# The first scan's sum over states, carried by adding DMAs in seven of its eight rounds

## The chip, the cores and the metric

The kernel runs as one program on 1 core of one Trainium2 chip. The core has a matrix engine (TensorE, PE in the profile), a vector engine (VectorE, DVE), an activation engine (ScalarE, ACT), a general engine (GpSimd, POOL) and a queue engine (SyncE, SP), and 16 DMA engines. The metric is the device time of one execution in microseconds; the kernel before takes 1863.68 us (median of 3 runs, 1863.4 to 1864.88).

## The reference

Four sequences of 512 tokens of width 512 go through two layers. Layer 0 adds a selective state-space block and a quantized feed-forward block; layer 1 adds a cross attention and a mixture of experts. The change lies in the state-space block, for the first sequence:

```python
A = -jnp.exp(A_log)
def step(state, xs):
    d_t, B_t, C_t, u_t = xs
    dA = jnp.exp(d_t[..., None] * A)
    state = state * dA + (d_t * u_t)[..., None] * B_t[:, None, :]
    y_t = jnp.einsum('ben,bn->be', state, C_t)
    return (state, y_t)
y = y + D[None, :, None] * u
y = y * jax.nn.silu(z)
```

There are 512 channels, 512 steps and 16 states. For each state n the kernel forms delta*u*B_n, scans it along time with the decay exp(delta*A_n), multiplies by C_n and sums the 16 products onto D*u.

## The kernel before

Every engine has a program of its own, written out by hand; semaphores alone order the engines against each other. Each engine executes its program in order.

The channels lie on 128 partitions in 4 chunks (EC), so one state's data is a tile of 128x2048 f32, 1 MB. The states go in pairs: eight rounds (TC = 8) of two states, i = 0 and i = 1 (GH = 2). In the first scan the work shares its time with the packing of the feed-forward weights into signs (`ternary` on DVE, `w_turned` on PE, `w_out` on ACT) and with the key projections of the attention (`first_k`, `first_sums` on PE; `first_out`, `first_sums_out` on ACT; stores by SP). Later scans lie beside the attention and are not touched.

In a round of the first scan DVE runs `times_b` (du times B, into `hb[i]`), then `scans` (four scans of 128x512 over `hb[i]`) for each of the two states, then `times_c` for both, and then, in rounds 0 to 5, `ternary` for the weights two rounds on. ACT makes the decays `dA[i]` one round ahead. The product with C of state 0 goes into the tile `xc`, that of state 1 stays in place in `hb[1]` (`hc_first`, line 215).

PE sums: `y_sum` waits for the product (`hc_done`) and multiplies it by the identity into four PSUM banks, `y_first`, one for each chunk, which were started with D*u. Its end raises `y_added`, for which DVE waits before it writes `hb[1]` or `xc` again. After the eighth round `gate_y` on DVE takes y from the four banks, times silu(z), into `u`; PE then transposes `u` (`scan_end`) and the first turn of the feed-forward block begins.

GpSimd has almost no work in this stretch: one power of 128x80 (`key_rms`), the diagonals for the next convolution after the last products, and the `rstd` of the layer norm behind the gate. SP loads the broadcast B and C of the round after next when both products of a round are done (`bc_load`), the next weights into `stage`, and the key weights, and stores keys.

Of the kernel before, what the change touches and what calls it, by code (L numbers as in the profile page):

```python
# [16 lines left out]
ALU = mybir.AluOpType  # L17
# [12 lines left out]
EC = DI // P  # L30
# [3 lines left out]
GH = 2  # L34
# [29 lines left out]
FIRST_SCAN = 0  # L64
TC = 8
# [42 lines left out]
def program(nc, t):  # L108
    ctx = ExitStack()
    with ctx:  # L110
        def sb(name, shape, dt=F32):
            return ctx.enter_context(nc.sbuf_tensor(name, shape, dt))

        def sem(name):
            return ctx.enter_context(nc.semaphore(name))
# [9 lines left out]
        ident = sb("ident", [P, P])  # L125
# [37 lines left out]
        def part(at, w):  # L163
            return arena[:, at:at + EC * w].rearrange("p (e w) -> p e w", e=EC)
        u = part(0, L)
# [49 lines left out]
        hc_first = [xc[:], hb[1]]  # L215
# [100 lines left out]
        y_first = [ps[0], ps[1], po, pd]  # L316
# [34 lines left out]
        ud_done = sem("ud_done")  # L351
# [2 lines left out]
        scan_done = [sem("scan_done0"), sem("scan_done1")]  # L354
        hc_done = [sem("hc_done0"), sem("hc_done1")]
        y_added = sem("y_added")
        sz_done = sem("sz_done")
        yz_done = sem("yz_done")
        ln_step = sem("ln_step")
# [90 lines left out]
        def k_at(U, groups, kind, j):  # L450

            use = K_OFF[kind] + j
            return use % 2, U * K_HALF + groups * PP_HALF + use // 2 + 1
# [345 lines left out]
        def _(pool):  # L799
# [23 lines left out]
            def rstd(kind, call):  # L823
                pool.wait_ge(ln_step, 10 * call + 9)
                nc.gpsimd.tensor_tensor(ln_r[:, kind], ln_ve[:, kind], minus_half[:, 0:NT], ALU.pow).then_inc(ln_pow, 1)
# [7 lines left out]
            def key_rms(end, groups, cols):  # L833

                for h in range(GH):
                    bank, n = k_at(end - 1, groups, "SS", h)
                    pool.wait_ge(pp_drained[bank], n + 1)
                dst, src = cols(rms_k), cols(ssv_k)
                half = minus_half[:, 0:1].rearrange("p (o n) -> p o n", o=1).broadcast_to(tuple(src.shape))
                nc.gpsimd.tensor_tensor(dst, src, half, ALU.pow).then_inc(rms_k_done, 1)  # L840

            def first_columns(b0, b1):
                def cols(t):
                    return t[:].rearrange("p (b n) -> p b n", b=B)[:, b0:b1, 0:G_FIRST * GH * NT]
                return cols
# [10 lines left out]
                return cols  # L856

            rstd(0, 0)
            key_rms(G_FIRST * 2, 0, first_columns(1, 3))
            def turn(b, off, scan):  # L860
                if scan:
                    diagonals(b + 1)
                rstd(1, 3 * b + 1)
                if b == 0:
                    key_rms(U_FIRST, 0, first_columns(0, 1))
                _, full, _, n = at(turn_of(b, off), ("F1", NT - 1), HG - 1)
                pool.wait_ge(full, n)
                nc.gpsimd.memset(v_ones, 1.0).then_inc(ones_set, 1)
                key_rms(units_after(b) - 1, b * NG, turn_columns(b))
                rstd(2, 3 * b + 2)  # L870

                def expert_load(e):

                    for dst, name in ((m_up[:, :, :, 0], "m_w1T"), (m_up[:, :, :, 1], "m_w3T"), (m_w2, "m_w2T")):
                        src = dram[name].rearrange("e (c p) m -> e p c m", p=P)
                        nc.gpsimd.dma_start(dst[:, e], src[e]).then_inc(mw_in, 16)

                def group(g):
                    G = b * NG + g
                    row_rms(G)  # L880
                    if is_first(g):
                        key_rms(units_after(b), b * NG, late_columns(b))
                        if not scan:
                            for i in range(2, 4):
                                _, full, _, n = at(turn_of(B - 1, OFF_LAST), ("POST", 0), i)
                                pool.wait_ge(full, n)
                            nc.gpsimd.dma_start(s_w1, dram["s_w1T"].rearrange("(c p) m -> p c m", p=P)).then_inc(mw_in, 16)
                        rstd(0 if scan else 3, 3 * b + 3)
                        if not scan:
                            rstd(3, 3 * b + 4)  # L890
                            rstd(3, 3 * b + 5)
                    if not scan:
                        expert_load(g)
                for_groups(pool, group)
# [542 lines left out]
        def _(dve):  # L1437
# [61 lines left out]
            def times_b(s, g, i):  # L1499
                bc_i, in_, n = bc_of(s, g, i)  # L1500
                dve.wait_ge(in_, n)
                if s is FIRST_SCAN:
                    g = g[0] * 2 + g[1]
                if s is FIRST_SCAN and i == 0:
                    dve.wait_ge(hc_done[i], g + 1)
                else:
                    dve.wait_ge(y_added, s * DS + g * GH + i + 1)
                V.tensor_tensor(hb[i], du, bc_i[:, 0:1, :].broadcast_to((P, EC, L)), ALU.mult).then_inc(dbu_done[i], 1)  # L1508
# [9 lines left out]
            def times_c(s, g, i):  # L1518
                bc_i, _, _ = bc_of(s, g, i)
                dst = hb[i]  # L1520
                if s is FIRST_SCAN:
                    g = g[0] * 2 + g[1]
                    dst = hc_first[i]
                    if i == 0:
                        dve.wait_ge(y_added, g * GH + 1)
                dve.wait_ge(scan_done[i], 4 * (s * NG + g) + 8)
                V.tensor_tensor(dst, hb[i], bc_i[:, 1:2, :].broadcast_to((P, EC, L)), ALU.mult).then_inc(hc_done[i], 1)  # L1527

# [53 lines left out]
            def gate_y(s):  # L1582

                dve.wait_ge(sz_done, 4 * s + 4)
                dve.wait_ge(y_added, DS * s + DS + 2)
                for e in range(EC):
                    y = y_first[e][:] if s is FIRST_SCAN else u[:, e]
                    V.tensor_tensor(u[:, e], y, (dA[0] if s else sz_first)[:, e], ALU.mult).then_inc(yz_done, 1)
# [40 lines left out]
            for r in range(TC):  # L1629
                for i in range(GH):  # L1630
                    times_b(FIRST_SCAN, (r // 2, r % 2), i)
                    scans(0, r, i)
                for i in range(GH):
                    times_c(FIRST_SCAN, (r // 2, r % 2), i)
                if r + 2 < TC:
                    ternary((r + 2) // 2, r % 2, 1 if r + 2 < HG else 2)
            for i in range(2):
                dve.wait_ge(stage_used[i], TC // 2)
            gate_y(0)

            def turn(b, off, scan):
# [336 lines left out]
        def _(pe):  # L1978
            def mm(out, lhsT, rhs, first, last, **kw):
                return nc.tensor.matmul(out, lhsT, rhs, start=first, stop=last, **kw)  # L1980
# [47 lines left out]
            def scan_end(s, turn_):  # L2028
                pe.wait_ge(yz_done, EC * s + EC)
                for k in range(NT):  # L2030
# [2 lines left out]
                        m = nc.tensor.transpose(bank[:, e * P:(e + 1) * P], u[:, e, k * P:(k + 1) * P], ident[:])  # L2033
                    m.then_inc(full, 1)

            def y_sum(g, i):

                pe.wait_ge(hc_done[i], g + 2)
                for e in range(EC):
                    m = mm(y_first[e][:], ident[:], hc_first[i][:, e], False, True, skip_group_check=True)  # L2040
                m.then_inc(y_added, 1)
# [68 lines left out]
            def first_k(n, h):  # L2110
                k_turned(n, 0, min(n // G_FIRST + 1, B - 1), h)

            def first_sums(n, h):
                k_sums(n, 0, k_sq_first, h)
# [6 lines left out]
            tern(1, range(4))  # L2121
            for h in range(GH):
                first_k(1, h)
            pe.wait_ge(ud_done, EC)
            for e in range(EC):
                mm(y_first[e][:], ident[:], u[:, e], True, True)
            for h in range(GH):
                first_sums(1, h)
            for r in range(TC):
                units = round_units(r)  # L2130
                if r == 0:
                    y_sum(r, 0)
                for h in range(GH):
                    first_k(units[0], h)
                if r:
                    y_sum(r, 0)
                first_sums(units[0], 0)
                y_sum(r, 1)
                first_sums(units[0], 1)
                for n in units[1:]:  # L2140
                    for h in range(GH):
                        first_k(n, h)
                if r + 2 < TC:
                    tern(r + 2, range(0, 2))
                for n in units[1:]:
                    first_sums(n, 0)
                if r + 2 < TC:
                    tern(r + 2, range(2, 4))
                for n in units[1:]:
                    first_sums(n, 1)  # L2150
# [410 lines left out]
            e = expert_values(pe_tbl[0:1, 0, :])  # L2561
            for j in range(NB):
# [3 lines left out]
                if j == NB // 2 - 1:  # L2566
                    e = e + expert_values(pe_tbl[0:1, 1, :])
# [76 lines left out]
```

## Time and profile before

| | |
|---|---|
| time, median of 3 | 1863.68 us |
| span of the profiled execution | 1866.0 us |
| PE, DVE, ACT, POOL busy | 1779.9, 1206.6, 1086.9, 258.6 us |
| first scan's rounds on DVE | 48.08 to 212.23 us |
| gate of the first scan on DVE | from 220.70 us |

The span runs from the first to the last instruction of one profiled execution. Shares over the whole span hide that the stages have different limits: over the span PE is busy 95% and DVE 65%, in the first scan DVE is the fuller one. The stretches below are read in time from the span's start. In the timeline a matmul of f32 appears as two MATMUL rows, so a `y_sum` of four matmuls is eight rows there.

### The profile page before, as it was taken

To read this page: it belongs to the slowest core of one execution; us is meant where nothing else is said; L and a number is where in the kernel's file an instruction comes from. 1 tells how busy PE (TensorE), PEld (TensorE's weight loads), DVE (VectorE), ACT (ScalarE), POOL (GpSimd) and SP (SyncE) were. 2 spreads that over 40 slices of the span, in tenths; PEclk is the share of its full clock that TensorE was granted. 3 is DMA by queue.
4 is the path that set the end of the run, shared out by engine and by line. 5 is a ranking of instruction groups with operands and counts; after the bars stand their busy time and mean duration, and the time that the engine had idled before them with its cause. 6 is when DMAs were issued, how large, how long until landed. Compare 5 with 4: busy or idle time off the path is not lost.

```text
span 1866.0 us, 26239 instructions
## 1 busy us (share of the span) xinstructions
PE 1779.9 (95%) x8434; PEld 1139.2 (61%) x8434; DVE 1206.6 (65%) x1549; ACT 1086.9 (58%) x2450; POOL 258.6 (14%) x250
## 2 busy tenths in 40 slices
PE   8899999999999999999999999998899999988998
PEld 4455545767765476767645676775457767644553
DVE  6999778977785798777678977776442010114542
ACT  5767458766754785666657765664445545445450
POOL 0002011100100020000101100010031101105570
PEclk9999999999999999999999999999899999998999
DMA  7355312333221232323122233323134342401535
GB/s 228 100 170 160 111 42 68 96 86 100 79 84 63 63 97 85 84 80 106 57 86 69 80 90 83 91 79 119 46 130 85 70 87 67 85 26 68 153 122 178
DMA packets 112891, 176.03 MB, mean 94 GB/s; under 512 B 11936, under 2 KB 64416, under 8 KB 112304
## 3 DMA queue, kind: packets, MB, share of 16 engines
q1 hardware_dynamic: 97776, 157.20, 27.9%
q0 software_dynamic: 14224, 16.28, 4.2%
q10 hardware_dynamic: 816, 1.57, 0.3%
q8 instruction: 45, 0.74, 0.2%
q14 instruction: 30, 0.25, 0.0%
HBM read 146.29 MB, written 35.02 MB: 97 GB/s over the span
## 4 chain that ended last, share of the span: by engine, by line
PE 80%; DVE 9%; ACT 6%; issue 3%; POOL 1%; ACTq 0%; DVEq 0%; POOLq 0%
PE ps L1980 28%; PE pp L1980 18%; PE px L1980 17%; PE pd L1980 6%; PE po L1980 5%; DVE arena L1516 3%; DVE arena L1508 2%; PE pp L2336 1%; ACT hbuf L1277 1%; PE pd L2307 1%; PE po L2307 1%; DVE arena L1527 1%; DVE fsc L1680 1%; PE ps L2176 1%; POOL xg_dram L903 0%
## 5 line engine op out<-in xcount | busy, mean ns | idle before, releaser
L1516 DVE TENSOR_TENSOR_SCAN arena<-arena 128x512 f32<-128x512 f32 x256 | 292.3, 1204 | 0.7
L1277 ACT ACTIVATE hbuf<-ps,shift,rms_k 128x512 f32<-128x512 f32 x256 | 198.5, 777 | 123.3 <-PE ps L1980 115.7
L1980 PE MATMUL ps<-qkT_rows 128*128 128x512 f32 x512 | 250.7, 601 | 6.7 <-ACT hbuf L1277 2.8
L1980 PE MATMUL pp<-wq,xnT 128*128 128x256 f32 x1024 | 231.2, 379 | 2.9 <-issue 2.9
L1980 PEld LDWEIGHTS pp<-wq,xnT 128*128 128x128 f32 x1024 | 189.9, 190 | 26.9 <-ACT xnT L1232 3.6
L831 POOL TENSOR_TENSOR rms<-ssv,minus_half 128x4 f32<-128x4 f32 x64 | 79.6, 1244 | 860.3 <-ACT ssv L1253 860.3
L1016 ACT ACTIVATE arena<-arena,a_neg 128x512 f32<-128x512 f32 x256 | 163.7, 722 | 0.0
L1980 PEld LDWEIGHTS po<-v_ext,hbuf 128*128 128x128 f32 x768 | 105.9, 191 | 61.2 <-issue 61.2
L1980 PEld LDWEIGHTS ps<-qkT_rows 128*128 128x128 f32 x512 | 82.2, 190 | 83.6 <-ACT hbuf L1277 58.2
L1508 DVE TENSOR_TENSOR arena<-arena,bc 128x2048 f32<-128x2048 f32 x56 | 126.3, 2287 | 6.7 <-issue 5.6
L1735 DVE TENSOR_TENSOR xc<-xc,px 128x512 f32<-128x512 f32 x64 | 43.4, 677 | 134.2 <-PE px L1980 134.2
L1980 PE MATMUL px<-wo,oT 128*128 128x512 f32 x256 | 121.8, 596 | 6.0 <-issue 6.0
L1527 DVE TENSOR_TENSOR arena<-arena,bc 128x2048 f32<-128x2048 f32 x52 | 118.7, 2282 | 0.0
L1271 ACT ACTIVATE qkT_rows<-pp 128x512 f32<-128x512 f32 x64 | 37.9, 597 | 137.4 <-PE pp L2336 137.4
L1980 PE MATMUL ps<-wo,oT 128*128 128x512 f32 x256 | 115.7, 592 | 0.0
L1980 PE MATMUL ps<-wv,ctx_att 128*128 128x256 f32 x512 | 115.7, 379 | 0.0
L1534 DVE TENSOR_TENSOR arena<-arena 128x2048 f32<-128x2048 f32 x48 | 110.0, 2292 | 5.2 <-ACT arena L1008 1.8
L1980 PE MATMUL pd<-v_ext,hbuf 128*128 128x129 f32 x768 | 106.7, 275 | 0.0
L1980 PE MATMUL po<-v_ext,hbuf 128*128 128x129 f32 x768 | 106.5, 275 | 0.0
L1980 PEld LDWEIGHTS ps<-wv,ctx_att 128*128 128x128 f32 x512 | 97.3, 190 | 13.2
L1980 PE MATMUL px<-v_ext,hbuf 128*128 128x129 f32 x512 | 99.0, 275 | 0.0
L1980 PE MATMUL pp<-ctx_att,wk 128*128 128x512 f32 x200 | 96.5, 625 | 1.0 <-issue 0.7
(341 smaller groups left out, 3027.0 us busy)
## 6 DMA issues: line engine op xcount, KB each, us to landing
bc<-bc_dram SPq DMA_DIRECT2D x56, 512.0 KB, 5.5
wo<-in_Wo SPq DMA_DIRECT2D x32, 512.0 KB, 3.6
wq<-in_Wq SPq DMA_DIRECT2D x32, 512.0 KB, 3.6
qkT_rows<-kt_dram SPq DMA_DIRECT2D x32, 512.0 KB, 4.5
hbuf<-in_w SPq DMA_DIRECT2D x8, 1024.0 KB, 9.4
wv<-in_Wv SPq DMA_DIRECT2D x32, 256.0 KB, 2.9
wk<-in_Wk SPq DMA_DIRECT2D x25, 256.0 KB, 3.0
kt_dram<-xnT SPq DMA_DIRECT2D x12, 512.0 KB, 3.3
```

Source lines behind the costliest of these rows:

```text
L831: nc.gpsimd.tensor_tensor(rms[:, j], ssv[:, j], half, ALU.pow).then_inc(rms_done, 1)
L1016: nc.scalar.activation(dA[i][:, e], delta[:, e], ACT.Exp, scale=a_neg[:, e, bass.ds(g * GH + i, 1)]).then_inc(exp_done[i], 1)
L1271: nc.scalar.activation(qT[:, h], pp[bank][:], ACT.Copy).then_inc(pp_drained[bank], 1)
L1277: nc.scalar.activation(pT[:, h, k], ps[s_use % 2][:], ACT.Exp, bias=shift[:, 0:1], scale=rms_k[:, bass.ds(G * (GH * NT) + (h * NT + k), 1) ...
L1508: V.tensor_tensor(hb[i], du, bc_i[:, 0:1, :].broadcast_to((P, EC, L)), ALU.mult).then_inc(dbu_done[i], 1)
L1516: V.tensor_tensor_scan(hb[i][:, e], dA[i][:, e], hb[i][:, e], 0.0, ALU.mult, ALU.add).then_inc(scan_done[i], 1)
L1527: V.tensor_tensor(dst, hb[i], bc_i[:, 1:2, :].broadcast_to((P, EC, L)), ALU.mult).then_inc(hc_done[i], 1)
L1534: V.tensor_tensor(u, u, hb[i], ALU.add).then_inc(y_added, 1)
L1680: V.tensor_reduce(fsc[:, 1, 0, k:k + 1], hbuf[:, k % 2], AX.X, ALU.max, apply_absolute_value=True).then_inc(hq_step, 1)
L1735: V.tensor_tensor(xc[:, k], xc[:, k], px[bank][:], ALU.add).then_inc(px_drained[bank], 1)
L1980: return nc.tensor.matmul(out, lhsT, rhs, start=first, stop=last, **kw)
L2307: m = nc.tensor.transpose(o_bank[h][:, k * P:(k + 1) * P], o_rows[:, h, k], ident[:])
```

## The change

The sum over states leaves PE for seven rounds. GpSimd issues, for each product of rounds 0 to 6, a DMA of 1 MB that adds it onto `u` in SBUF, which already holds D*u. Each of these 14 DMAs waits for its product and for the DMA before it to have landed (`y_moved`), since all add onto the same bytes. They stand in GpSimd's program ahead of `key_rms`. In round 7 PE starts the four banks from `u` (`y_start`, which waits for all 14) and adds the two last products as before. DVE now runs the product with C of state 0 between the two states' scans, and waits for `y_moved` instead of `y_added` before it writes over `xc` and `hb[1]`.

```diff
+            def product_added(g, i):
+                if g == i == 0:
+                    pool.wait_ge(ud_done, EC)
+                else:
+                    pool.wait_ge(y_moved, 16 * (g * GH + i))
+                pool.wait_ge(hc_done[i], g + 2)
+                nc.gpsimd.dma_start(u, hc_first[i], accum_op=ALU.add).then_inc(y_moved, 16)
+            for g in range(TC - 1):
+                for i in range(GH):
+                    product_added(g, i)
             key_rms(G_FIRST * 2, 0, first_columns(1, 3))
...
                 if s is FIRST_SCAN and i == 0:
                     dve.wait_ge(hc_done[i], g + 1)
+                elif s is FIRST_SCAN:
+                    if g:
+                        dve.wait_ge(y_moved, 16 * g * GH)
...
-                    if i == 0:
-                        dve.wait_ge(y_added, g * GH + 1)
+                    if i == 0 and g:
+                        dve.wait_ge(y_moved, 16 * (g * GH - 1))
...
                 for i in range(GH):
                     times_b(FIRST_SCAN, (r // 2, r % 2), i)
                     scans(0, r, i)
-                for i in range(GH):
                     times_c(FIRST_SCAN, (r // 2, r % 2), i)
...
+            dve.sem_inc(y_added, (TC - 1) * GH)
             gate_y(0)
...
+            def y_start():
+                pe.wait_ge(y_moved, 16 * (TC - 1) * GH)
+                for e in range(EC):
+                    mm(y_first[e][:], ident[:], u[:, e], True, True)
...
             for r in range(TC):
                 units = round_units(r)
-                if r == 0:
+                for h in range(GH):
+                    first_k(units[0], h)
+                if r == TC - 1:
+                    y_start()
                     y_sum(r, 0)
                 for h in range(GH):
-                    first_k(units[0], h)
-                if r:
-                    y_sum(r, 0)
-                first_sums(units[0], 0)
-                y_sum(r, 1)
-                first_sums(units[0], 1)
+                    first_sums(units[0], h)
+                if r == TC - 1:
+                    y_sum(r, 1)
```

The order of DVE in round 1, before (L1508 is `times_b`, L1516 a scan, L1527 `times_c`; `xnT` holds the odd rounds' B and C, `arena` the tiles `hb`):

```order
L1508 TENSOR_TENSOR arena<-arena,xnT 128x2048 [waits signs_done,hc_done0,bc_odd_in0]
L1516 SCALAR_TENSOR_TENSOR arena<-arena 128x512 [waits exp_done0,dbu_done0]
L1516 SCALAR_TENSOR_TENSOR arena<-arena 128x512 [waits exp_done0] x3
L1508 TENSOR_TENSOR arena<-arena,xnT 128x2048 [waits y_added,bc_odd_in1]
L1516 SCALAR_TENSOR_TENSOR arena<-arena 128x512 [waits exp_done1,dbu_done1]
L1516 SCALAR_TENSOR_TENSOR arena<-arena 128x512 [waits exp_done1] x3
L1527 TENSOR_TENSOR xc<-arena,xnT 128x2048 [waits scan_done0,y_added]
L1527 TENSOR_TENSOR arena<-arena,xnT 128x2048 [waits scan_done1]
```

And the same round in the changed kernel (L1525 is `times_b`, L1533 a scan, L1544 `times_c`):

```order
L1525 TENSOR_TENSOR arena<-arena,xnT 128x2048 [waits signs_done,hc_done0,bc_odd_in0]
L1533 SCALAR_TENSOR_TENSOR arena<-arena 128x512 [waits exp_done0,dbu_done0]
L1533 SCALAR_TENSOR_TENSOR arena<-arena 128x512 [waits exp_done0] x3
L1544 TENSOR_TENSOR xc<-arena,xnT 128x2048 [waits scan_done0,y_moved]
L1525 TENSOR_TENSOR arena<-arena,xnT 128x2048 [waits y_moved,bc_odd_in1]
L1533 SCALAR_TENSOR_TENSOR arena<-arena 128x512 [waits exp_done1,dbu_done1]
L1533 SCALAR_TENSOR_TENSOR arena<-arena 128x512 [waits exp_done1] x3
L1544 TENSOR_TENSOR arena<-arena,xnT 128x2048 [waits scan_done1]
```

The product of state 0 has moved ahead of state 1, so each `times_c` now stands right behind the scans that it reads; two waits have changed their semaphore.

The order of PE at the end of round 7, before, up to the transposes behind the gate (`ps`, `po`, `pd` hold `y_first`; `ones,dsum` are `first_sums`):

```order
L1980 MATMUL ps<-xc,ident 128x512 [waits hc_done0]
L1980 MATMUL ps<-xc,ident 128x512
L1980 MATMUL po<-xc,ident 128x512
L1980 MATMUL pd<-xc,ident 128x512
L1980 MATMUL pp<-ones,dsum 128x1 [waits k_squares,pp_drained0]
L1980 MATMUL pp<-ones,dsum 128x1 x3
L1980 MATMUL ps<-arena,ident 128x512 [waits hc_done1]
L1980 MATMUL ps<-arena,ident 128x512
L1980 MATMUL po<-arena,ident 128x512
L1980 MATMUL pd<-arena,ident 128x512
```

And in the changed kernel, from `y_start` to the first row of the last `y_sum`:

```order
L1997 MATMUL ps<-arena,ident 128x512 [waits y_moved]
L1997 MATMUL ps<-arena,ident 128x512
L1997 MATMUL po<-arena,ident 128x512
L1997 MATMUL pd<-arena,ident 128x512
L1997 MATMUL ps<-xc,ident 128x512 [waits hc_done0]
L1997 MATMUL ps<-xc,ident 128x512
L1997 MATMUL po<-xc,ident 128x512
L1997 MATMUL pd<-xc,ident 128x512
L1997 MATMUL pp<-ones,dsum 128x1 [waits k_squares,pp_drained0]
L1997 MATMUL pp<-ones,dsum 128x1 x3
L1997 MATMUL pp<-ones,dsum 128x1 [waits k_squares,pp_drained1]
L1997 MATMUL ps<-arena,ident 128x512 [waits hc_done1]
```

Four matmuls from `u`, with a wait for all adding DMAs, have come in ahead of the last round's sums; both `first_sums` stand ahead of the last `y_sum`.

The order of GpSimd behind the first layer norm, in the changed kernel (the first three and the last of the 14 DMAs; of before the same rows without the DMAs):

```order
L826 TENSOR_TENSOR ln_r<-ln_ve,minus_half 128x4 [waits ln_step,const_set]
L868 DMA arena<-xc 128x2048 [waits hc_done0,ud_done]
L868 DMA arena<-arena 128x2048 [waits hc_done1,y_moved]
L868 DMA arena<-xc 128x2048 [waits hc_done0,y_moved]
L868 DMA arena<-arena 128x2048 [waits hc_done1,y_moved]
L841 TENSOR_TENSOR rms_k<-ssv_k,minus_half 128x2x40 [waits pp_drained1,pp_drained0]
L816 TENSOR_TENSOR bc<-ident,conv_w 128x1024 [waits hc_done1,hc_done0]
L826 TENSOR_TENSOR ln_r<-ln_ve,minus_half 128x4 [waits ln_step]
```

The power of 128x80, the diagonals and the next `rstd` now stand behind 14 DMAs.

## Rows read from the trace of the kernel before

**Rows 1.** The page: its first line, the span

```profile
span 1866.0 us, 26239 instructions
```

**Rows 2.** Stretches: busy PE, PEld, DVE, ACT, POOL (rows); PE clock, DMA share, GB/s

```profile
134.00:155.00 21.00, 19.60 (x98) 11.43 (x97) 20.67 (x16) 14.68 (x28) 0.00 (x0) 1.00 0.60 172
176.00:194.00 18.00, 16.60 (x86) 9.56 (x85) 17.76 (x12) 11.30 (x23) 0.00 (x0) 1.00 0.41 120
212.20:220.70 8.50, 8.50 (x30) 4.42 (x28) 0.03 (x2) 1.60 (x4) 1.90 (x1) 1.00 0.53 173
```

**Rows 3.** DVE's timeline, rounds 0 to 7: start, us, operation, idle before

```profile
61.68 2.27 DVE L1527 TENSOR_TENSOR xc<-arena,bc 128x2048 f32<-128x2048 f32 x1
...
83.55 2.27 DVE L1527 TENSOR_TENSOR xc<-arena,xnT 128x2048 f32<-128x2048 f32 x1
...
133.95 2.29 DVE L1508 TENSOR_TENSOR arena<-arena,bc 128x2048 f32<-128x2048 f32 x1 [0.21 <-DVE v_ext L1476]
136.28 4.57 DVE L1516 TENSOR_TENSOR_SCAN arena<-arena 128x512 f32<-128x512 f32 x4
...
143.07 4.57 DVE L1516 TENSOR_TENSOR_SCAN arena<-arena 128x512 f32<-128x512 f32 x4
147.56 2.27 DVE L1527 TENSOR_TENSOR xc<-arena,bc 128x2048 f32<-128x2048 f32 x1
...
152.32 1.29 DVE L1475 TENSOR_SCALAR qkT_rows<-hbuf,w_inv 128x2048 bf16<-128x2048 f32 x1
...
189.77 2.27 DVE L1527 TENSOR_TENSOR xc<-arena,bc 128x2048 f32<-128x2048 f32 x1
...
207.75 2.27 DVE L1527 TENSOR_TENSOR xc<-arena,xnT 128x2048 f32<-128x2048 f32 x1
209.94 2.29 DVE L1527 TENSOR_TENSOR arena<-arena,xnT 128x2048 f32<-128x2048 f32 x1
220.70 1.29 DVE L1588 TENSOR_TENSOR arena<-ps,hbuf 128x512 f32<-128x512 f32 x2 [8.47 <-PE pd L1980]
```

**Rows 4.** PE's timeline at the end of the first scan

```profile
200.77 3.68 PE L1980 MATMUL pp<-ctx_att,wk 128*128 128x512 f32 x8
...
207.43 5.37 PE L1980 MATMUL pp<-ctx_att,wk 128*128 128x512 f32 x8 [0.67 <-issue]
...
216.88 1.96 PE L1980 MATMUL ps<-arena,ident 128*128 128x512 f32 x4
...
220.40 0.95 PE L1980 MATMUL pp<-ones,dsum 128*128 128x1 f32 x8
```

**Rows 5.** Stretches of 1 us, PE alone: busy, clock, DMA share, GB/s

```profile
102.00:103.00 1.00, 1.00 (x15) 1.00 1.06 424
47.00:48.00 1.00, 0.00 (x0) 0.70 0.21 84
50.00:51.00 1.00, 0.52 (x6) 0.50 0.00 0
54.00:55.00 1.00, 1.00 (x4) 0.89 0.00 0
```

**Rows 6.** DMA issues of the whole span: KB each, us to landing

```profile
wq<-in_Wq SPq DMA_DIRECT2D x32, 512.0 KB, 3.6
xs<-in_x SPq DMA_DIRECT2D x4, 1024.0 KB, 6.8
arena<-in_s_w1T POOLq DMA_DIRECT2D x1, 512.0 KB, 5.1
```

**Rows 7.** DMA issues in the rounds, 48 to 212 us

```profile
hbuf<-in_w SPq DMA_DIRECT2D x4, 1024.0 KB, 12.0
```

**Rows 8.** GpSimd's timeline in and behind the first scan

```profile
159.14 13.45 POOL L840 TENSOR_TENSOR rms_k<-ssv_k,minus_half 128x80 f32<-128x80 f32 x1 [121.92 <-ACT ssv_k L1079]
230.50 1.01 POOL L825 TENSOR_TENSOR ln_r<-ln_ve,minus_half 128x4 f32<-128x4 f32 x1 [16.23 <-DVE ln_ve L1545]
```

More of the change, by code:

```diff
@@ L356, in program @@
         y_added = sem("y_added")
+        y_moved = sem("y_moved")
         sz_done = sem("sz_done")
@@ L2123, in _ @@
                 first_k(1, h)
-            pe.wait_ge(ud_done, EC)
-            for e in range(EC):
-                mm(y_first[e][:], ident[:], u[:, e], True, True)
             for h in range(GH):
```

## The prediction

> **What bounds the kernel now.** I read the span first [rows 1], then the busy time by stretch through the first scan [rows 2], then DVE's own timeline there [rows 3]. In the round at 134 to 155 us DVE is busy 20.67 of 21 us, PE 19.60 and ACT 14.68: DVE sets the pace of the rounds, PE is close behind, at full clock. The reader is to see in DVE's rows that nothing waits inside a round: each operation starts where the last ends, and the one idle time shown there is 0.21 us. The exception stands at the end: DVE's last product starts at 209.94 and takes 2.29, so it ends at 212.23, but the gate starts at 220.70, with 8.47 us idle, put down to PE. In the same stretch PE is busy 8.50 of 8.50 us [rows 2]: rounds 6 and 7 have no weights to pack, DVE runs them faster than PE can, and PE ends late. This tail of 8.47 us is all that a faster PE can win in the first scan; inside the rounds PE is not what DVE waits for.
>
> **The change part by part.** *PE's sums.* The last `y_sum` is eight rows that start at 216.88; the work after it starts at 220.40, so it takes 3.52 us at full clock [rows 4]. Fourteen of sixteen go: 49 us of PE's work. `y_start` (the same four matmuls, 3.5 us) is moved from before round 0 into round 7. None of it shortens the rounds, where DVE is the bound; it shortens the tail. PE then no longer lags: when the last product is there it has only `y_sum` to run, 3.5 us at full clock.
>
> The clock is the question. With PE idle at 47 to 48 us the granted clock was 0.70 in that stretch, 0.50 at 50 to 51, half of which PE worked again, and 0.89 at 54 to 55 [rows 5]; the levels are 2.4 and 1.2 GHz (1.00 and 0.50), and the low one held for about 3.6 us of the new work. Eight key matmuls that met the low level in the tail took 5.37 us against 3.68 [rows 4]. With 7 us less work in a round PE will idle ahead of the last product, so I let the last `y_sum` run 3.6 us at half rate (4 of its 8 rows) and the rest at full: 5.3 us. Should `y_start` be held up by the last add, PE stays busy instead and the full clock comes with it, but then `y_start`, `y_sum` and the key sums (3.5 + 3.5 + 1.9 us) reach past the last product, which again ends about 5.3 us behind it. With 0.3 us for the two handovers the new tail is 5.6 us: a gain of 8.5 - 5.6 = 2.9 us. The bounds are 4.7 us (3.5 us at full clock) and 1.2 us (7.0 us at half).
>
> *DVE's order.* An operation that needs the one before it starts 0.04 us after its end (133.95 + 2.29 = 136.24, next at 136.28); one that does not starts 0.08 us ahead of it (143.07 + 4.57 = 147.64, next at 147.56) [rows 3]. Each round gets two more such dependences, scans to product: 2 x 0.12 x 8 rounds = 1.9 us lost, all of it on the path.
>
> *The adds.* No row of before adds by DMA, so I bound it. A plain 512 KB load takes 3.6 us from SP's queue, 5.1 us from GpSimd's, 1 MB takes 6.8 us from SP's [rows 6]. The highest rate in a stretch is 424 GB/s [rows 5], at which 512 KB take 1.24 us; so a GpSimd DMA has 5.1 - 1.24 = 3.9 us that do not grow with size. Low end, if the read of the destination is free: 3.9 + 2.5 = 6.4 us. High end, if each further 512 KB costs the 3.2 us between 3.6 and 6.8 and both operands must be read (2 MB): 5.1 + 3 x 3.2 = 14.7 us. I take the fixed part of the GpSimd row and two reads at the highest rate: 3.9 + 4.9 = 8.8 us, since the add has to read `u` as well.
>
> The Trainium skill (DMA: Bandwidth & Descriptors, section on the anatomy of a SWDGE DMA) fits such a DMA with about 2.0 us plus bytes over 436e3 per us. That would be 4.4 us for a plain 1 MB, against 6.8 us in this trace's rows from another queue [rows 6]; with two reads it gives 6.8 us for an add, and with it every add would be hidden and the time would be the 1862.7 of the hidden case below. The row decides for me.
>
> Two adds a round follow each other strictly, so a round cannot be shorter than both. They meet other traffic: 172 GB/s over 21 us is 3.6 MB [rows 2], 8.5 us at 424 GB/s; with the broadcasts and weights of the fuller rounds I take 9.1. The adds hold the DMA engines 2 x 4.9 = 9.8 us of about 21, 46%, so some 4.2 us of the other traffic falls on them: 17.6 + 4.2 = 21.8 us a pair. In round 6 it is 120 GB/s over 18 us, 2.2 MB or 5.1 us, of which 54% gives 2.8: 20.4 us.
>
> DVE's room for a pair is from one state-0 product to the next, plus the 0.24 us of its new order: 83.55 - 61.68 + 0.24 = 22.1 us in rounds 0 and 1, (189.77 - 147.56)/2 + 0.24 = 21.3 in rounds 2 to 5 (both from rounds 4 and 5), and 207.75 - 189.77 + 0.24 = 18.2 from round 6 to 7 [rows 3]. So rounds 0 and 1 hide their pairs, four rounds wait 0.5 us each and round 6 waits 2.2 us: 4.2 us. The wait stands before `times_b` of state 1; behind it queue the scans, the product and the weights' signs, and for those wait PE's packing and SP's broadcast loads, so each wait shifts the whole stage.
>
> *Other queues.* GpSimd's power of 13.45 us [rows 8] moves from 159 us to behind the last add's issue, about 204 us, and ends near 219, the diagonals (1.90 us [rows 2]) near 221; its next urgent work, the `rstd` at 230.50 [rows 8], has 9 us of cover. If the last add is issued over 9 us late, each further microsecond is paid. SP's and ACT's programs are unchanged, and PE reaches their banks earlier, not later.
>
> *The sum.* -2.9 + 1.9 + 4.2 = +3.2 us. The working is in the profiled execution, 1866.0 us, which is 2.3 us (0.12%) above the median of the runs; a difference carries over: 1863.7 + 3.2 = 1867 us.
>
> **The rivals.** *Adds hidden.* If an add takes at most about 8.5 us with its collisions as above, no round waits, and -2.9 + 1.9 = -1.0: 1862.7, between 1861 (full clock in the tail) and 1864.4 (half). For it: 6.4 us is possible by the rows. Against: it needs the second read nearly free. *Adds far slower than a round: the other side.* Place: the wait before `times_b` of state 1 in every round; price: pair minus room; it decides from about 9 us for one add. The four loads of 1 MB inside the rounds took 12.0 us, collisions included [rows 7]; with GpSimd's 5.1 - 3.6 = 1.5 us more, 13.5 each, a pair takes 27 us: 2 x 4.9 + 4 x 5.7 + 8.8 = 41 us, so 1863.7 - 1.0 + 41 = 1904. At the high end, 14.7 us and the collisions on top, it would be about 1949. For it: the adds are the traffic with the most bytes to read, and the DMA share is 0.60 already [rows 2]. Against: these loads come from HBM in bursts beside others. *GpSimd held off by the signs.* Behind each round's second product DVE starts the two sign operations, 1.29 us each from f32 to bf16 [rows 3], in just the time in which GpSimd is to write that add's descriptors. If it cannot while they run, the pair grows by some 2.4 us in rounds 2 to 5 and 3.3 us in rounds 0 and 1, where eight smaller ones stand: 2 x 3.0 + 4 x 2.9 + 2.2 = 19.8 us of waits, 1863.7 - 1.0 + 19.8 = 1883. The Trainium skill (SBUF — State Buffer, section Who interferes with whom) states such a lock for VectorE's two-port modes; no run here shows it yet.
>
> **How the numbers follow.** A difference below 0.2% (3.7 us) can't be told from no change here. My forecast, pairs about as long as a round (time 1862 to 1875), has 0.38: 0.20 within 0.2%, 0.18 slower. Hidden has 0.30: 0.20 within, 0.10 faster, since the clock and the second half of the tail may give more than I count. Far slower has 0.22, held off 0.10, both slower. Together: faster 0.10, same 0.40, slower 0.50. The range of 1861 to 1900 leaves out the better part of faster and the upper half of far slower, under 0.2.
>
> **What would show it.** The landing time of the adds: 8.8 us alone, 10 to 12 beside other loads. DVE's waits before `times_b` of state 1: none in rounds 0 and 1, about half a microsecond after, 2 us in round 7. A gap of about 0.12 us more ahead of each product. The gate 5 to 6 us behind the last product, with a granted clock of 0.5 ahead of it. GpSimd's power starting after 200 us and its `rstd` not late. The forecast is wrong if the adds land in under 8 or over 10 us on average, or if PE still lags at the gate by 8 us.

## The result and the profile after

The changed kernel takes 1897.97 us (median of 4 runs, 1897.46 to 1899.87): 34.3 us more than before, ratio 1.0181 with an interval of 1.0166 to 1.0195. It is slower, by 1.8%. My point was 1867 us, +3.2 us; the measured loss is ten times that. The time lies within the range of 1861 to 1900, but near its upper end and by another way than the one I had called likeliest.

The span of the profiled execution is 30.1 us longer (the execution profiled before was a long one, so this is 4 us less than the medians differ). The whole of it is there by the gate of the first scan (251.47 us, before 220.70, +30.8); what follows is as long as before. So only the rounds and their tail, the time from DVE's last product to the gate, have to be explained.

The page of after, its first line:

```profile
span 1896.1 us, 26041 instructions
```

The rounds by stretch, with the columns of [rows 2] (busy PE, PEld, DVE, ACT, POOL; PE clock, DMA share, GB/s):

```profile
134.00:155.00 21.00, 5.45 (x13) 2.59 (x13) 16.83 (x12) 5.71 (x11) 2.56 (x2) 0.59 0.87 221
155.00:176.00 21.00, 9.49 (x74) 6.96 (x72) 15.89 (x14) 13.36 (x25) 0.86 (x1) 0.78 0.86 245
176.00:194.00 18.00, 14.27 (x81) 9.09 (x81) 13.02 (x11) 11.11 (x21) 1.72 (x2) 0.87 0.86 206
```

The last column but one is the main reading. The share of the DMA engines, 0.60 and 0.41 in [rows 2], is now 0.86 to 0.87. PE, which was relieved of sums, is not only less busy (5.45 of 21 us): it stands still for most of the first stretch, with the granted clock at 0.59 on the mean. And DVE, which waited for 0.21 us at most inside a round [rows 3], is busy 16.83 of 21. Its operations themselves are as long as before (2.29 us for a product, 4.57 for four scans; 2.27 to 2.29 and 4.57 in [rows 3]), so DVE loses its time between them and not inside them.

What DVE waits for from 48 to 252 us (instruction, what it waited for: us in total, times, longest):

```profile
DVE arena L1605 <- PE pd L1997: 17.1, 1, 17.1
DVE w_scale L1483 <- ACT qk_rows L1053: 8.0, 2, 4.6
DVE arena L1525 <- DMA arena<-arena: 4.7, 3, 2.4
DVE arena L1525 <- DMA xnT<-bc_dram: 3.9, 1, 3.9
DVE arena L1525 <- DMA bc<-bc_dram: 1.2, 1, 1.2
DVE arena L1533 <- ACT arena L1030: 0.9, 1, 0.9
```

And PE in the same stretch, its two waits on DMAs; below them its only one before, from 48 to 222 us:

```profile
PE pp L1997 <- DMA wk<-in_Wk: 40.6, 5, 15.6
PE pp L1997 <- DMA ctx_att<-in_ctxT: 12.3, 2, 11.9
```
```profile
PE pp L1980 <- DMA ctx_att<-in_ctxT: 0.4, 1, 0.4
```

The account closes to 0.7 us. DVE's last product ends at 234.42 us, 22.2 later than before. The rows from `w_scale` to L1533 give 18.7, and the dependences of DVE's new order 2.75 (measured below); 0.7 is left. The tail is 17.1 us instead of the 8.5 of [rows 3], +8.6. Of the 30.8 us, only 4.7 are DVE waiting for an adding DMA.

Two timelines show the tail, DVE's (start, us, operation, idle before) and PE's:

```profile
232.13 2.29 DVE L1544 TENSOR_TENSOR arena<-arena,xnT 128x2048 f32<-128x2048 f32 x1
251.47 1.29 DVE L1605 TENSOR_TENSOR arena<-ps,hbuf 128x512 f32<-128x512 f32 x2 [17.06 <-PE pd L1997]
```

```profile
223.55 6.05 PE L1997 MATMUL pp<-ctx_att,wk 128*128 128x512 f32 x8 [4.84 <-DMA wk<-in_Wk]
...
232.67 6.61 PE L1997 MATMUL pp<-ctx_att,wk 128*128 128x512 f32 x8 [0.72 <-issue]
239.12 1.88 PE L1997 MATMUL ps<-arena,ident 128*128 128x512 f32 x4
...
247.69 1.96 PE L1997 MATMUL ps<-arena,ident 128*128 128x512 f32 x4
```

When the last product is there, at 234.42, PE is still in its last key unit (the eight rows of `first_k` matmuls that read one load of key weights). It began late, since the unit ahead of it had waited for its load (the row of 223.55), and it runs mostly at half rate: 6.61 us for the eight rows that take 3.68 in [rows 4]. `y_start` (239.12), both sums and the key sums all follow it.

The chain of waits through this stretch (start, us, what) names the loads. Between them stand PE's key units:

```profile
84.09 9.03 DMA wk<-in_Wk
...
108.61 9.35 DMA wk<-in_Wk
...
132.17 17.75 DMA wk<-in_Wk
...
163.94 13.76 DMA ctx_att<-in_ctxT
...
191.05 8.46 DMA wk<-in_Wk
...
216.43 7.03 DMA wk<-in_Wk
```

These are 256 KB of key weights (512 KB for the context), issued by SP as before. Their place in the kernel is tight: one buffer, `wk`, is loaded again when a key unit has read it, and the next unit waits for it. The DMA view of 48 to 250 us (KB each, median us to landing; the first row a queue with its packets, MB and share of the engines):

```profile
q0 software_dynamic: 2016, 14.68, 36.0%
...
arena<-xc POOLq DMA_DIRECT2D x7, 1024.0 KB, 7.8
arena<-arena POOLq DMA_DIRECT2D x7, 1024.0 KB, 11.2
kt_dram<-wq SPq DMA_DIRECT2D x8, 512.0 KB, 8.7
hbuf<-in_w SPq DMA_DIRECT2D x4, 1024.0 KB, 15.2
wk<-in_Wk SPq DMA_DIRECT2D x15, 256.0 KB, 3.1
```

Two rows of the same view before, from 48 to 220 us:

```profile
kt_dram<-wq SPq DMA_DIRECT2D x8, 512.0 KB, 3.8
wk<-in_Wk SPq DMA_DIRECT2D x15, 256.0 KB, 2.9
```

The queue's row is the adds: 36.0% of 202 us over 14 of them is 5.2 us of all engines each. Much of the other traffic lands later: the weights in 15.2 us instead of 12.0 [rows 7], the stores of the keys in 8.7 instead of 3.8. The median of `wk` hides its loss (3.1, before 2.9): PE waits for five of its fifteen loads, and the slowest took 17.7 us (before 7.9).

### The profile page after: what moved, and what is told of

It reads as the page before. It is cut to its first block, busy times and chain, and to the rows that moved or that the text cites. A ratio compares the mean times of both kernels' runs of the same rounds, so it can differ in the third digit from the quotient of the medians.

```text
span 1896.1 us, 26041 instructions
## 1 busy us (share of the span) xinstructions
PE 1754.6 (93%) x8322; PEld 1129.7 (60%) x8322; DVE 1208.5 (64%) x1549; ACT 1086.0 (57%) x2450; POOL 270.8 (14%) x264
## 4 chain that ended last, share of the span: by engine, by line
PE 83%; ACT 7%; DMA 4%; DVE 3%; issue 2%; POOL 1%; SPq 0%; ACTq 0%; DVEq 0%; POOLq 0%
PE ps L1997 28%; PE pp L1997 21%; PE px L1997 18%; PE pd L1997 6%; PE po L1997 5%; DMA wk<-in_Wk 3%; PE pp L2356 1%; ACT hbuf L1291 1%; DMA ctx_att<-in_ctxT 1%; ACT arena L1030 1%; PE pd L2327 1%; PE po L2327 1%; DVE fsc L1697 1%; PE ps L2196 1%; POOL xg_dram L917 0%
## 5 line engine op out<-in xcount | busy, mean ns | idle before, releaser
L1533 DVE TENSOR_TENSOR_SCAN arena<-arena 128x512 f32<-128x512 f32 x256 | 292.2, 1204 | 1.7 <-ACT arena L1030 0.9
L1997 PE MATMUL pp<-ctx_att,wk 128*128 128x512 f32 x200 | 116.3, 733 | 54.3 <-DMA wk<-in_Wk 40.6
L1525 DVE TENSOR_TENSOR arena<-arena,bc 128x2048 f32<-128x2048 f32 x56 | 126.4, 2288 | 10.1 <-issue 5.6
L1544 DVE TENSOR_TENSOR arena<-arena,bc 128x2048 f32<-128x2048 f32 x52 | 118.7, 2283 | 0.1
L1997 PEld LDWEIGHTS pp<-ctx_att,wk 128*128 128x128 f32 x200 | 46.1, 241 | 107.9 <-issue 94.6
## 6 DMA issues: line engine op xcount, KB each, us to landing
arena<-arena POOLq DMA_DIRECT2D x7, 1024.0 KB, 11.2
```

The source lines that it names most:

```text
L1533: V.tensor_tensor_scan(hb[i][:, e], dA[i][:, e], hb[i][:, e], 0.0, ALU.mult, ALU.add).then_inc(scan_done[i], 1)
```

## The experiments

The theory (A, where letters stand in an expectation): the adds fill the DMA engines, and SP's loads, which PE waits for, land late; DVE and the gate follow PE. Its rivals: the lower clock of a PE with less to do (B); the loads' place in SP's queue rather than the room in the engines; the size of the packets (P); and the adds' own price on DVE's path. Eleven kernels ran, in three groups with runs of the kernel before beside each; the ratios are to those.

**No adds.** `u` gets no products in rounds 0 to 6, so y is short of them; orders and waits stay.

```diff
-nc.gpsimd.dma_start(u, hc_first[i], accum_op=ALU.add).then_inc(y_moved, 16)
+pool.sem_inc(y_moved, 16)
```

> The changed kernel without its 14 adding DMAs: GpSimd raises their semaphore by itself, so y lacks the products of rounds 0 to 6; DVE's order and PE's relief stay. Theory A (the adds' traffic makes the key-weight loads of SP's queue land late, PE waits for them, and through PE the weights' signs and the gate come late): the waits for the key weights go, the gate comes 5 to 6 us behind the last product, time 1861 to 1864. Rival B (PE without its sums idles, falls to the low clock and runs the key projections late by itself, whatever the DMAs do): the key matmuls still take 5 to 6.6 us for eight rows, PE is late at the gate, time 1880 or more.

Measured: 1868.06 us (1861 to 1864 expected), 1.0007 (0.9994 to 1.0021): no change beside its own runs of the kernel before. All the loss goes with the adds. Its PE and DVE from 134 us, the waits of PE from 48 to 262, DVE's last product with the gate, and PE at the end:

```profile
134.00:155.00 21.00, 13.23 (x79) 8.45 (x77) 20.15 (x17) 14.65 (x27) 0.00 (x0) 0.83 0.58 193
```
```profile
PE pp L1997 <- DMA wk<-in_Wk: 12.6, 3, 5.8
```
```profile
213.48 2.29 DVE L1544 TENSOR_TENSOR arena<-arena,xnT 128x2048 f32<-128x2048 f32 x1
222.39 1.29 DVE L1605 TENSOR_TENSOR arena<-ps,hbuf 128x512 f32<-128x512 f32 x2 [6.62 <-PE pd L1997]
```
```profile
204.06 6.14 PE L1997 MATMUL pp<-ctx_att,wk 128*128 128x512 f32 x8
210.03 1.88 PE L1997 MATMUL ps<-arena,ident 128*128 128x512 f32 x4
```

B falls: PE has as little to do as in the changed kernel, its clock is 0.83 in this stretch, and nothing is lost, since DVE stays at 20.15 of 21. The waits for key weights did not go, as I had expected; 12.6 us are left, since PE comes to the loads sooner (they land in 2.9 us in the median, as before). An early PE's waits are harmless; those of a late PE cost. And the tail is 6.6 us though no add can hold it up: the key unit meets the low clock (6.14 us), then `y_start` and the sums follow.

**Plain copies in place of adds.** The same DMAs without the second read; each overwrites `u`, so that of D*u and the 14 products only the last product is left in y.

```diff
-nc.gpsimd.dma_start(u, hc_first[i], accum_op=ALU.add).then_inc(y_moved, 16)
+nc.gpsimd.dma_start(u, hc_first[i]).then_inc(y_moved, 16)
```

> The 14 DMAs copy the product over u instead of adding it (y is wrong), same bytes written, one read instead of two. If the second read is what loads the engines (theory A, first form): landing near 6.5 us, key weights land a few us late at most, time 1864 to 1872. If an add costs the engines no more than a copy (theory A, second form): landing times of 8 and 11 us as in the changed kernel and 1890 to 1898. Rival B expects 1895 too, since PE's work is the same.

Measured: 1878.29 us, 1.0054 (1.0035 to 1.0073), between the two forms that were expected. From its DMA view, 48 to 250 us:

```profile
q0 software_dynamic: 2016, 14.68, 18.6%
```

That is 2.7 us of all engines for a copy (18.6% of 202 us over 14) against 5.2 for an add, 1.9 times. PE waits 26.0 us for key weights, the tail is 11.8. With half the engine time about three tenths of the loss are left (0.54 of 1.81%; by the medians 13 of 34 us). The Trainium skill (Collectives: The Full Stack, Part 3, on why ReduceScatter is half of AllGather) says that the add of a ReduceScatter reads two sources for each chunk where an AllGather's copy reads one; 1.9 agrees.

**Order alone.** The kernel before with each product behind its scans.

```diff
                 for i in range(GH):
                     times_b(FIRST_SCAN, (r // 2, r % 2), i)
                     scans(0, r, i)
-                for i in range(GH):
                     times_c(FIRST_SCAN, (r // 2, r % 2), i)
```

> The kernel before with one edit: each state's product with C directly behind its scans. My sum's term: two more dependences of 0.12 us a round, 1.9 us on DVE's path by the gate unless the tail in which PE lags takes it up. Expected 1863.7 to 1865.6; below 1863.5 would say that the earlier product helps PE in the last round.

Measured: 1867.95 us (1863.7 to 1865.6 expected), 1.0009 (0.9998 to 1.0019): no change beside its own runs of the kernel before. DVE's last product there, and the gate:

```profile
212.68 2.29 DVE L1527 TENSOR_TENSOR arena<-arena,xnT 128x2048 f32<-128x2048 f32 x1
221.01 1.29 DVE L1588 TENSOR_TENSOR arena<-ps,hbuf 128x512 f32<-128x512 f32 x2 [6.04 <-PE pd L1979]
```

The product ends 2.75 us later than before, 0.34 us a round where I had 0.24; but the gate starts only 0.3 later, since PE had been late there anyway.

**Key loads from another queue.** The changed kernel, with the first scan's loads of key weights and context issued by ACT instead of SP.

```diff
-                k_dma(n, G, 0, k_stage_first[n % 2], n + 1 - U_FIRST + G_FIRST if ...
+                k_dma(n, G, 0, k_stage_first[n % 2], None)
...
+                    act.dma_start(wk[:], src[:, :, g * GW:(g + 1) * GW]).then_inc(wk_in, 16)
```

> The changed kernel with the first scan's key-weight and context loads issued from ACT's queue when ACT sees the second bank of keys, so that they no longer stand behind the broadcast and weight loads in SP's queue. Theory A in its queue form (the loads are late because they stand behind 2 MB in one queue that the adds slow): key weights land in 4 to 6 us, PE waits little, time 1868 to 1878. Its bandwidth form (the DMA engines are full, whatever the queue): they land 8 us and more after issue, time above 1888. Rival B: 1890 or more.

Measured: 1903.82 us, 1.0197 (1.0179 to 1.0214). PE's wait on them:

```profile
PE pp L2005 <- DMA wk<-in_Wk: 49.8, 5, 17.7
```

Out of SP's queue they land no sooner: 4.5 us from issue in the median and 20.3 at most, against 3.1 and 17.7, and 49.8 us of waits instead of 40.6. The place in the queue falls as the cause. The Trainium skill (DMA: Bandwidth & Descriptors, Issuing engines are not separate DMA queues) says that whichever engine issues, the DMAs run on the same 16 engines and interleave; these rows agree.

**Each add in four.** One DMA for each chunk, so that a row is 2 KB and not 8.

```diff
-nc.gpsimd.dma_start(u, hc_first[i], accum_op=ALU.add).then_inc(y_moved, 16)
+for e in range(EC):
+    nc.gpsimd.dma_start(u[:, e], hc_first[i][:, e], accum_op=ALU.add).then_inc(y_moved, 16)
...
```

> The changed kernel with each adding DMA cut into four, one for each channel chunk, so that its rows are 2 KB instead of 8 KB; same bytes, four issues of 0.85 us each on GpSimd. Theory P (the 256 KB key-weight loads, in rows of 1 KB, are late because the DMA engines take turns by row and an add's row of 8 KB is eight times as long): key weights land in 5 us or so, PE's wait for them falls from 40.6 to under 15 us, time 1868 to 1882. Theory Q (the engines have too many bytes to move, rows do not matter): the waits stay above 30 us and the time is 1890 to 1905.

Measured: 1897.84 us, 1.018 (1.0163 to 1.0197), the changed kernel's time. P falls as a way to win: PE still waits 33.5 us for key weights. The four held the engines longer than the one (42.9% of 202 us over 14 MB is 6.2 us each), so what shorter rows do at equal load is not shown. What moved is where the time shows:

```profile
DVE arena L1526 <- DMA arena<-arena: 29.8, 6, 6.6
```

**A second buffer for the key weights.** The changed kernel, with `wk_b` and each load one unit earlier.

```diff
+        wk_b = sb("wk_b", [P, CC, GW])
...
-                    pe.wait_ge(wk_in, n * 16 + 16)
+                    pe.wait_ge(wk_b_in if n % 2 else wk_in, 16 * (n // 2 + 1))
+                    w = (wk_b if n % 2 else wk)[:, :, :]
```

> The changed kernel with a second buffer for the key weights of the first scan, so that each is loaded one unit (some 11 us) earlier; same traffic. If PE's wait for these loads is the way by which the adds cost time (theory A): that wait falls from 40.6 to under 10 us, the weights' signs no longer wait for ACT (8.0 us), what stays is the adds' own 4.7 us, the late broadcasts and the two context loads: time 1872 to 1884. If the wait is only one face of full DMA engines: another load takes its place and the time stays above 1890.

Measured: 1880.32 us, 1.0077 (1.006 to 1.0094). Of its waits:

```profile
DVE arena L1536 <- DMA arena<-arena: 16.0, 2, 11.5
DVE arena L1616 <- PE pd L2008: 7.3, 1, 7.3
```

PE waits for no key weights any more, and 17.6 us are back, about half. The tail is short (7.3). Now DVE waits for the adds, 16.0 us. As I read it, the 4.7 us of the changed kernel were small because other waits had already made its rounds longer; take those away and the next one stands there.

**The traffic alone.** The kernel before in DVE's new order, with the 14 adds issued beside PE's sums; what they add up in `u` is overwritten unread. DVE waits for PE's sums as before and for the adds too.

```diff
+                pool.wait_ge(hc_done[i], g + 2)
+                nc.gpsimd.dma_start(u, hc_first[i], accum_op=ALU.add).then_inc(y_moved, 16)
...
```

> The kernel before with DVE's new order and the 14 adding DMAs beside PE's sums, which stay as before and alone give y; the sum in u is overwritten unread by the gate. Theory A: the traffic by itself delays the key weights, and PE has 49 us of sums more to run than the changed kernel, so 1890 to 1910. Rival B (PE's idle time and low clock in the changed kernel are the cause): PE is busy and at full clock, 1864 to 1872.

Measured: 1900.42 us, 1.0184 (1.0167 to 1.0201). One stretch and DVE's waits:

```profile
134.00:155.00 21.00, 20.12 (x96) 11.61 (x94) 18.57 (x15) 14.49 (x26) 1.71 (x2) 0.92 0.96 249
```
```profile
DVE arena L1524 <- DMA arena<-arena: 19.4, 4, 13.4
DVE w_scale L1483 <- ACT qk_rows L1053: 5.6, 1, 5.6
```

Nothing was taken off PE, in the stretch shown it is busy 20.12 of 21 at a clock of 0.92, and the loss is the same. The cause is the traffic, not the emptier PE. Which wait shows it differs: PE waits for no key weights here, against what I had expected, though 11.3 us for a context (from 179 us, its clock then 0.67 from 176 to 194); most of the loss is DVE's own wait for the adds.

**Half the adds.** Only state 0's products by DMA (7 adds); state 1's stay on PE.

```diff
-                for i in range(GH):
-                    product_added(g, i)
+                product_added(g, 0)
...
```

> Half the dose: only state 0's product of rounds 0 to 6 goes by adding DMA (7 adds); state 1's stays on PE, and u joins in round 7. Theory A: each round has one add of 4.9 us of the engines beside 3.6 MB of loads and they fit, key weights land at most a few us late, time 1865 to 1874. If one add a round is enough to make a key load late (round robin by row): 1878 to 1886.

Measured: 1875.75 us, 1.0063 (1.0046 to 1.008), between the two forecasts (up to 1874, from 1878). The adds hide, DVE waits for none; the tail is 10.4 us and `w_scale` waits 5.1.

**Half the adds and two buffers.**

> The changed kernel with only the first state's products of rounds 0 to 6 by adding DMAs (7 adds; the second state's on PE) and with a second key-weight buffer whose load goes out one unit earlier. Theory, the loads behind PE are what full DMA engines delay: each of the two edits took some 18 to 22 us off alone (1880.3 and 1875.8), and what each leaves is not the same wait, so together 1866 to 1870 us, no PE wait on key weights, under 3 us of DVE waiting on adds. Rival, the adds cost by themselves (their dependences, their landing) whatever the loads do: the time stays at the 1876 of the half adds alone.

Measured: 1868.56 us, 1.0028 (1.0016 to 1.0041), within the forecast. The two gains don't add up: alone they are 17.6 and 22.2 us, together more than the whole loss, and here 29.4. There is no PE wait on key weights, and the adds land in 13.0 us without DVE or PE waiting for them. Even so it doesn't win, and its last row says why:

```profile
225.60 1.29 DVE L1614 TENSOR_TENSOR arena<-ps,hbuf 128x512 f32<-128x512 f32 x2 [9.50 <-PE pd L2006]
```

**Two buffers on the kernel before**, the control to this.

> The kernel before with the second key-weight buffer alone, its load one unit earlier. Theory: the kernel before waits for no key weights in the rounds of the first scan, so the buffer gains nothing there: 1862 to 1867 us, and what it gave the changed kernel (18 us) was the repair of a wait that the adds had made. Rival, the buffer is worth time by itself: 1855 us or less, and then less of the 18 us is the adds' doing.

Measured: 1863.27 us, 0.9993 (0.9984 to 1.0002). No change: what the buffer gave the changed kernel is the repair of a wait that the adds had made. (In the profiled execution the last key unit comes without the low clock, 3.68 us, and the gate at 218.18; over the 11 runs that can't be told from nothing.)

**The last products first**, a try at the tail of the kernel before: in round 7 both sums ahead of the key unit.

```diff
-                if r == 0:
+                if r in (0, TC - 1):
                     y_sum(r, 0)
+                if r == TC - 1:
+                    y_sum(r, 1)
```

> The kernel before, with one thing moved: in round 7 both sums of products stand ahead of the key unit on PE, not behind its first part. The last product of DVE ends at 212.2 us; the four matmuls of its sum take 2 to 3.5 us and the gate starts 1.8 us behind them: gate at 216.3 to 217.8 instead of 220.7. Theory, the gate is on the path: 1860 us (1859 to 1861). Rival, PE's own work sets the end, and the key unit, moved some 5 us later, hands the gain back: 1863.7.

Measured: 1869.84 us, 1.0027 (1.0015 to 1.0039): slower, a miss of both theories. PE and the gate:

```profile
210.47 3.78 PE L1980 MATMUL ps<-xc,ident 128*128 128x512 f32 x4 [3.31 <-DVE xc L1527]
```
```profile
220.75 1.29 DVE L1588 TENSOR_TENSOR arena<-ps,hbuf 128x512 f32<-128x512 f32 x2 [8.13 <-PE pd L1980]
226.90 1.48 DVE L1610 TENSOR_TENSOR xs<-xs,px 128x512 f32<-128x512 f32 x2 [3.67 <-PE px L2033]
```

The second of these before:

```profile
223.93 1.29 DVE L1610 TENSOR_TENSOR xs<-xs,px 128x512 f32<-128x512 f32 x2 [0.75 <-PE px L2033]
```

With nothing ahead of the product PE idles 3.31 us, the granted clock is 0.50 from 210 to 216 us, and the first sum takes twice its time (3.78 us against 1.88 for four rows). The gate comes at the same moment as before, and the key unit, moved behind the sums, now holds up the transposes behind it (226.90 instead of 223.93). In the kernel before the key unit ahead of the sums is what bore the low clock.

## Why the prediction was right or wrong

The sum gave +3.2 us and 34.3 were measured. That the range held the time is luck: its upper part was there for two rivals, and most of the loss stands in waits that neither of them names.

*What bounds the kernel: right.* DVE sets the pace of the rounds; the loss is the time that DVE waits or waits at the gate.

*The adds: right in size.* I forecast 4.9 us of engine time for an add; 5.2 were measured, and the second read is real (1.9 times a copy). Forecast 10 to 12 us of landing beside other loads, 7.8 and 11.2 in the medians of the two states; a pair of 21.8 in rounds 2 to 5 and 20.4 in round 6, where the landings of both add up to 21.4, 24.8, 23.3 and 21.2, and to 18.8. DVE waited 4.7 us for adds, 4.2 forecast. That last agreement is luck, as the run with two buffers shows (16.0 us); nor is it where I had it: 2.2 us of the forecast were to stand in round 7, and there DVE waits for no add. Over all 14 the landing is 10.3 us on the mean. By the prediction's last sentence that is a sign of its being wrong (over 10), though it had itself forecast 10 to 12 beside other loads; its other sign, PE late at the gate by 8 us or more, came plainly (17.1).

*Collisions: the step that failed.* I reckoned how much of the other traffic falls on the adds and charged it to the adds. The other half of the same collision, the adds falling on the other traffic, has no term in my sum: it stood at nothing. What it costs was measured: 8.0 us before the signs (ACT's sums of the weights come late because ACT waits for PE's late key units), 5.1 before the broadcasts of B and C, 0.9 behind ACT, and the growth of the tail (17.1 us, 6.6 without adds). I had even read the row that bears on it: 1 MB loads in the rounds took 12.0 us against 6.8 [rows 6, 7], so loads there already took longer at a share of 0.60.

*Other queues: wrong for the same reason.* "PE reaches their banks earlier, not later" took PE's loads as given. PE waited 53 us for them (20 without any add, harmless there; 0.4 before). The part on GpSimd was right: its power starts at 212.36 us, and the `rstd` behind the gate, at 261.28, is not late (POOL's timeline):

```profile
212.36 13.46 POOL L841 TENSOR_TENSOR rms_k<-ssv_k,minus_half 128x80 f32<-128x80 f32 x1
...
261.28 1.01 POOL L826 TENSOR_TENSOR ln_r<-ln_ve,minus_half 128x4 f32<-128x4 f32 x1 [24.82 <-DVE ln_ve L1562]
```

*The tail: wrong also without collisions.* Forecast 5.6 us, gain 2.9. Without any add it is 6.6, gain 1.9: the key unit at half rate and `y_start` stand ahead of the sums, so PE does lag. The low clock, forecast to cost the last sum 1.8 us (5.3 instead of 3.5), costs that key unit 2.5 (6.14 instead of 3.68). With the adds the tail is 17.1.

*DVE's order: undersized.* 1.9 us forecast, 2.75 measured; and I counted all of it on the path, where the order alone moved the gate 0.3 us.

*The rivals.* Hidden adds (1862.7) fall, but not for the reason I gave: they would not have helped, since with half of them, hidden, the time is still 1875.75. Far slower (1904) named a time near the result; its place, the wait before `times_b`, holds only 4.7 us in the changed kernel, though it is where the loss went when the adds ran beside an unchanged PE (19.4). Its mechanism, loads that wait for each other in full engines, was the nearest of the four; its price was put on one wait alone. GpSimd held off by the signs: it is there, but small. In the changed kernel only two of the 14 issues ran beside sign operations, and they took 1.05 and 1.70 us; the first of all took 1.17, the other eleven 0.85 to 0.86, whatever product or scan DVE ran. The longest, and the sign operation beside it (1.28 us without an issue beside it):

```profile
134.68 1.70 POOL L868 DMA_DIRECT2D arena<-arena  x1 [9.47 <-DMA arena<-xc]
```
```profile
134.89 1.41 DVE L1490 TENSOR_SCALAR v_ext<-hbuf,w_inv 128x2048 bf16<-128x2048 f32 x1
```

The plain copies show the same: 0.68, 0.73, 0.68 and 1.11 us beside signs, 0.53 otherwise but for the first. Of the 2.4 us and more a round that this rival had, under 1 us is there, in two rounds; the other issues came when no signs ran.

*What stays open.* Which of the late loads a given wait is due to moves from kernel to kernel (40.6 us on key weights in one, 29.8 on adds in another, at the same time in total). The runs show that the traffic costs some 34 us in three arrangements; why these agree so closely wasn't settled.

## What to carry to other kernels

Before moving work from a busy engine to DMAs, look at the share of the DMA engines in that very stretch and add the new bytes, with an accumulate counted at about two copies (5.2 us against 2.7 here). At a share of 0.86 most kinds of load here landed later than before, and at 0.59 to 0.73, with plain copies, PE still waited 26.0 us for key weights. The ones to fear are the small loads with a single buffer and no slack, as much as the new DMA itself. Price a collision in both directions, and follow each late load to whoever waits for it. Work taken off an engine that isn't waited for gained nothing here (1.0007 without the adds), and PE, left idle ahead of a critical step, met that step at half its clock (0.50 from 210 to 216 us in the last run).

## What was not expected of the hardware

An adding DMA of 1 MB within SBUF held the engines 5.2 us, a plain one 2.7; split from rows of 8 KB into rows of 2 KB it held them 6.2 us and was no kinder to its neighbours (the median of `wk` 5.1 us instead of 3.1). A load of 256 KB, 2.9 us in the median before, took up to 17.75 us beside adds, and no sooner from another queue. The landing of the adds in the kernel with half of them and two buffers was 13.0 us in the median, longer than in the changed kernel, and DVE waited for none there. GpSimd's issue of a DMA took longer beside DVE's f32 to bf16 sign operations (up to 1.70 us instead of 0.85) and not beside its f32 products.
